# Storing the last row tile of a graph layer from two queues, 64 partitions each

## The chip, the cores and the metric

The kernel runs on one core of one Trainium2 chip. The metric is device microseconds of one execution; lower is less time. The core's engines are TensorE (PE in the profile), VectorE (DVE), ScalarE (ACT), GpSimd (POOL) and SyncE (SP), each with its own instruction queue; they meet at semaphores. A transfer is issued by SP, ScalarE or GpSimd and carried out by 16 DMA engines; a waiting engine sees its completion in a semaphore that rises by 16.

## The reference

For 2048 nodes with 256 features and one adjacency matrix that serves as both edge types, a layer with two branches (attention and graph convolution), two gates, a residual and a normalisation over the features:

```python
type_sum_a = adj_a @ x;  type_sum_b = adj_b @ x
attn_a = sigmoid(concatenate([type_sum_a, x], axis=1) @ Wa.T + ba)
attn_b = sigmoid(concatenate([type_sum_b, x], axis=1) @ Wb.T + bb)
h = x @ W_sa
scores = (h @ a_sa[0, :Hd])[:, None] + (h @ a_sa[0, Hd:])[None, :]
e = where(adj_a != 0, exp(-leaky_relu(scores, 0.01)), 0.0)
x_a = (e / (sum(e, axis=1, keepdims=True) + 1e-05)) @ h
x_b = adj_b @ (x @ W_gcnb) + b_gcnb
return layernorm(x + sigmoid(attn_a * x_a + attn_b * x_b), axis=-1)
```

## The kernel before, in words

The 2048 rows are 16 tiles of 128 rows (JT = 16), in four blocks of four tiles (NB = 4, IT = 4). A first stage forms x times the weights in split half precision. Then, block by block, TensorE sums over the 16 source tiles: adjacency times the convolution's rows into the banks gcn, exponentials times the attention's rows into the banks att. ScalarE makes the exponentials and VectorE masks them.

The rest of a block (gates, mixing, tanh, residual, mean and variance, scaling) is done for blocks 0 to 2 while TensorE sums the next block. For the last block it is done tile by tile behind TensorE's last sums: tile_steps (line 777) on VectorE, tanh_mix and tile_normalise (lines 434 and 466) on ScalarE, the power for the standard deviation on GpSimd (line 345). ScalarE writes the scaled rows of the last block's tiles 0 to 2 into x_r (line 468), where each write raises res_out. For tile 3, the kernel's tile 15, VectorE writes them in normalise_last (line 811, the instruction of line 814), which raises last_out.

The result leaves from x_r. SP's queue holds all the stores: one of 512 KB for each of the first three blocks (line 294), then, in the loop over m from 12 to 15, one of 128 KB for each tile of the last block (line 301): 128 partitions with 256 single-precision numbers each. Before each store SP waits for the write of that tile: for res_out at m = 12, 13 and 14, for last_out at m = 15. Each store raises the semaphore stored by 16. Behind the loop SP waits until stored has counted all seven stores, (NB - 1 + IT) * 16. Line 68 in the profile stands for the end of the block, where every engine drains and they meet in a barrier.

ScalarE issues no transfers. Its queue ends with tile_normalise(2), the last pass of the loop at line 475. SP and ScalarE run their queues in order, so an instruction that waits holds up what stands behind it on that engine.

Of the kernel before, what the change touches and what calls it, by code (L numbers as in the profile page):

```python
# [29 lines left out]
P = 128  # L30
# [3 lines left out]
JT = N // P  # L34
# [32 lines left out]
def graph_layer(nc, xT, xrows, adjT, w_rhs, w_small, w_saT, a_cols, b_row, gate_bias, expo, eye, out):  # L67
    with ExitStack() as ctx:
        def sb(name, shape, dt):
            return ctx.enter_context(nc.sbuf_tensor(name, shape, dt))  # L70
# [4 lines left out]
        def sem(name):  # L75
            return ctx.enter_context(nc.semaphore(name))
# [50 lines left out]
        x_r = sb("x_r", [P, JT, D], F32)  # L127
# [95 lines left out]
        res_out = sem("res_out")  # L223
        last_out = sem("last_out")
        stored = sem("stored")

        sl_dram = nc.dram_tensor("sl_dram", (JT, P), F32, kind="Internal").ap()

# [11 lines left out]
        def cols(c):  # L240
            return slice(KT * CUT[c] * P, KT * CUT[c + 1] * P)
# [28 lines left out]
        @block.sync  # L270
        def _(sp):
            for c in range(NC):
                if c == 1:
                    sp.dma_start(w_f[:], w_rhs).then_inc(w_loaded, 16)
                sp.dma_start(x_t[:, cols(c)], xT[:, cols(c)]).then_inc(x_loaded[c], 16)
            sp.dma_start(wsat[:], w_saT).then_inc(v_loaded, 16)
            sp.dma_start(acols[:], a_cols).then_inc(v_loaded, 16)
            sp.dma_start(w6[:, :, 0:4], w_small).then_inc(v_loaded, 16)
            sp.dma_start(ident[:], eye).then_inc(eye_loaded, 16)
            sp.dma_start(zbias[:], gate_bias.partition_broadcast(P)).then_inc(misc_loaded, 16)  # L280
            sp.dma_start(bg[:], b_row.partition_broadcast(P)).then_inc(misc_loaded, 16)
            sp.dma_start(halfpow[:], expo.partition_broadcast(P)).then_inc(misc_loaded, 16)
            sp.wait_ge(sl_in_rows, 1)
            sp.dma_start(sl_dram, sl_rows[:]).then_inc(sl_stored, 16)
            sp.wait_ge(sl_stored, 16)
            for half, tiles in enumerate((slice(0, IT), slice(IT, JT))):
                sp.dma_start(sl_wide[:, tiles.start * P:tiles.stop * P],
                             sl_dram[tiles, :].rearrange("t p -> (t p)").partition_broadcast(P))\
                  .then_inc(sl_ready[half], 16)
            sp.wait_ge(adj_ready, NB * NG)  # L290
            sp.dma_start(x_r[:], xrows).then_inc(rows_loaded, 16)
            with sp.Fori(0, NB - 1) as b:
                sp.wait_ge(res_out, b * IT + IT)
                sp.dma_start(out[:, bass.ds(b * IT, IT), :],
                             x_r[:, bass.ds(b * IT, IT), :]).then_inc(stored, 16)
            for m in range(JT - IT, JT):
                if m < JT - 1:
                    sp.wait_ge(res_out, m + 1)
                else:
                    sp.wait_ge(last_out, 1)  # L300
                sp.dma_start(out[:, m, :], x_r[:, m, :]).then_inc(stored, 16)
            sp.wait_ge(stored, (NB - 1 + IT) * 16)


        @block.gpsimd
# [44 lines left out]
        def _(act):  # L350
# [77 lines left out]
            def gated_gcn(b, it, gates):  # L428
                act.wait_ge(mixa_done, b * IT + it + 1)
                act.wait_ge(gate_set, gates)  # L430
                nc.scalar.activation(mix_b[:, it, :], mix_a[:, it, :], ACT.Copy,  # L431
                                     scale=gate[:, it, 1:2]).then_inc(mixb_done, 1)

            def tanh_mix(b, it):
                act.wait_ge(mixc_done, b * IT + it + 1)
                nc.scalar.activation(th[:, it, :], mix_c[:, it, :], ACT.Tanh, scale=0.5).then_inc(th_done, 1)  # L436
# [25 lines left out]
            def gate_tanh(it):  # L462
                act.wait_ge(z_set, NB + it)
                nc.scalar.activation(th_z[:, it, :], z[:, it, :], ACT.Tanh, scale=0.5).then_inc(thz_done, 1)

            def tile_normalise(it):
                act.wait_ge(norm_set, NB + it)
                nc.scalar.activation(x_r[:, (NB - 1) * IT + it, :], res[:, it, :], ACT.Identity,
                                     scale=rstd[:, it:it + 1], bias=nmr[:, it:it + 1]).then_inc(res_out, 1)
# [5 lines left out]
            for it in range(IT):  # L475
                if it == IT - 1:
                    gated_gcn(NB - 1, it, NB + it)
                if it + 1 < IT - 1:
                    gated_gcn(NB - 1, it + 1, NB + it + 1)
                tanh_mix(NB - 1, it)  # L480
                if it in GCN_BESIDE:
                    gate_tanh(GCN_BESIDE[it])
                if it >= 1:
                    tile_normalise(it - 1)


        @block.vector
# [596 lines left out]
```

## Time and profile before

| | us |
|---|---|
| median of 3 runs | 181.83 |
| lowest, highest | 181.39, 181.90 |
| the profiled execution: its time | 181.99 |
| the profiled execution: its span, first to last instruction | 179.90 |
| busy time in that span: PE, DVE, ACT, POOL | 171.9, 144.3, 118.4, 19.6 |

Times in a trace count from the first instruction of the span. The granted clock of TensorE is 0.995 over the whole span. A stretch in the tables is given as start:end in us; the DMA share is the mean busy share of the core's 16 DMA engines in it, and GB/s what they moved. "To landing" is the time from the issue of a transfer to its completion.

### The profile page before, as it was taken

The numbers are of one execution on the slowest core, as the hardware profiler recorded it, in microseconds if no ns is written. First come the engines' busy times: TensorE is split into PE (matmuls) and PEld (weight loads), VectorE is DVE, ScalarE is ACT, GpSimd is POOL, SyncE is SP. The second block draws the span as 40 slices with busy tenths as digits, with TensorE's granted clock in tenths as the row PEclk, the third lists the DMA queues.
The fourth block names the chain that finished last, engine by engine and source line by source line (L and its number), as shares of the span: only waits on it lengthen the run. The fifth ranks groups of instructions, "written<-read, shape, count | busy, mean of one in ns | idle before, by whom it ended". The sixth has DMA issues, their size and how long they took to land.

```text
span 179.9 us, 4047 instructions
## 1 busy us (share of the span) xinstructions
PE 171.9 (96%) x1463; PEld 139.8 (78%) x1463; DVE 144.3 (80%) x307; ACT 118.4 (66%) x205; POOL 19.6 (11%) x32
## 2 busy tenths in 40 slices
PE   7999999999999999999999999999999999999950
PEld 3445554788888888888888888888888888888840
DVE  1598899899996744978969779799593979999783
ACT  2285964799955629489359793990996859737340
POOL 0114300311222100000120000004000000040111
PEclk9999999999999999999999999999999999999998
DMA  5996590799999968400002000000200000003001
GB/s 158 408 192 112 92 195 6 248 196 216 209 213 214 212 134 281 189 0 2 4 0 117 0 0 0 0 0 0 116 1 4 0 4 2 0 0 120 31 30 58
DMA packets 5646, 16.92 MB, mean 94 GB/s; under 512 B 1264, under 2 KB 2048, under 8 KB 5504
## 3 DMA queue, kind: packets, MB, share of 16 engines
q0 software_dynamic: 2304, 8.39, 24.5%
q1 hardware_dynamic: 3328, 8.34, 12.8%
q8 instruction: 9, 0.15, 0.3%
q14 instruction: 5, 0.04, 0.1%
HBM read 23.01 MB, written 2.11 MB: 140 GB/s over the span
## 4 chain that ended last, share of the span: by engine, by line
PE 84%; DVE 9%; issue 2%; ACT 2%; POOL 1%; POOLq 0%; DVEq 0%
PE gcn L942 15%; PE gcn L944 15%; PE att L958 15%; PE att L952 15%; PE att L954 15%; PE att L875 3%; PE gcn L831 2%; DVE x_parts L525 2%; ACT x_parts L371 1%; PE att L845 1%; DVE r_lo L637 1%; DVE w_lo L550 1%; POOL top_x L317 1%; DVE peaks_x L536 1%; PE gcn L836 1%
## 5 line engine op out<-in xcount | busy, mean ns | idle before, releaser
L952 PE MATMUL att<-r_hi,f_hi 128*128 128x257 f16 x256 | 61.6, 273 | 0.0
L954 PE MATMUL att<-r_lo,f_hi 128*128 128x256 f16 x256 | 61.5, 272 | 0.0
L942 PE MATMUL gcn<-r_hi,adj 128*128 128x258 f16 x256 | 60.0, 273 | 0.0
L944 PE MATMUL gcn<-r_lo,adj 128*128 128x258 f16 x256 | 59.8, 273 | 0.0
L499 DVE SCALAR_TENSOR_TENSOR f<-f,cap,adj 128x512 f32<-128x512 f32 x64 | 45.0, 745 | 17.9 <-ACT f L352 16.5
L958 PE MATMUL att<-r_hi,f_lo 128*128 128x257 f16 x256 | 44.9, 273 | 0.0
L352 ACT ACTIVATE f<-sl_wide,expo_b 128x512 f32<-128x512 f32 (+1 forms) x64 | 42.5, 713 | 0.7 <-DMA sl_wide<-sl_dram 0.7
L508 DVE TENSOR_TENSOR f_lo<-f,f_hi 128x1024 f16<-128x1024 f32 x32 | 38.9, 1219 | 3.5 <-ACT f_hi L359 2.7
L359 ACT CAST f_hi<-f 128x1024 f16<-128x1024 f32 x32 | 33.1, 1035 | 10.3 <-PE att L958 6.0
L958 PEld LDWEIGHTS att<-r_hi,f_lo 128*128 128x128 f16 x256 | 24.9, 97 | 3.5 <-DVE f_lo L508 0.3
L942 PEld LDWEIGHTS gcn<-r_hi,adj 128*128 128x128 f16 (+1 forms) x256 | 24.9, 97 | 3.4
L944 PEld LDWEIGHTS gcn<-r_lo,adj 128*128 128x128 f16 (+1 forms) x256 | 25.0, 98 | 3.3
L952 PEld LDWEIGHTS att<-r_hi,f_hi 128*128 128x128 f16 x256 | 24.9, 97 | 3.4
L954 PEld LDWEIGHTS att<-r_lo,f_hi 128*128 128x128 f16 x256 | 24.9, 97 | 3.1
L342 POOL TENSOR_TENSOR rstd<-var_eps,halfpow 128x4 f32<-128x4 f32 x3 | 5.9, 1958 | 93.3 <-DVE var_eps L718 93.3
L431 ACT ACTIVATE x_t<-x_t,gate 128x256 f32<-128x256 f32 x16 | 7.0, 498 | 11.4 <-DVE gate L686 8.0
L421 ACT ACTIVATE x_r<-x_parts,nmr,rstd 128x256 f32 (+1 forms) x12 | 6.2, 589 | 9.6 <-DVE nmr L723 9.6
L308 POOL DMA_DIRECT2D adj<-in_adjT x16 | 8.9, 557 | 25.3 <-DMA adj<-in_adjT 20.2
L436 ACT ACTIVATE x_t<-x_t 128x256 f32<-128x256 f32 x16 | 6.5, 417 | 4.6 <-DVE x_t L696 4.6
L415 ACT COPY x_parts<-gcn 128x258 f32<-128x258 f32 x12 | 4.7, 389 | 6.2 <-PE att L958 6.2
L875 PE MATMUL att<-w_hi,x_parts 128*128 128x512 f16 x32 | 8.7, 379 | 0.0
L703 DVE SCALAR_TENSOR_TENSOR x_parts<-x_t,x_r 128x256 f32<-128x256 f32 x16 | 6.6, 413 | 1.0 <-ACT x_t L436 1.0
(119 smaller groups left out, 145.1 us busy)
## 6 DMA issues: line engine op xcount, KB each, us to landing
adj<-in_adjT POOLq DMA_DIRECT2D x16, 512.0 KB, 6.8
x_r<-in_xrows SPq DMA_DIRECT2D x1, 2048.0 KB, 7.7
out_dram<-x_r SPq DMA_DIRECT2D x3, 512.0 KB, 2.7
x_t<-in_xT SPq DMA_DIRECT2D x2, 512.0 KB, 6.0
sl_wide<-sl_dram SPq DMA_DIRECT2D x1, 768.0 KB, 5.1
x_t<-in_xT SPq DMA_DIRECT2D x1, 640.0 KB, 7.5
w_f<-in_w SPq DMA_DIRECT2D x1, 512.0 KB, 4.8
out_dram<-x_r SPq DMA_DIRECT2D x4, 128.0 KB, 1.8
```

The source lines that it names most:

```text
L308: pool.dma_start(adj[:, n * GJ * IB:(n + 1) * GJ * IB], adjT[:, n * GJ * IB:(n + 1) * GJ * IB]).then_inc(adj_dma[n % 4], 16)
L352: nc.scalar.activation(f_32[:, jt % SF, :], sl_wide[:, bass.ds(b * IB, IB)], ACT.Exp, bias=expo_b[:, jt:jt + 1], scale=-(1.0 - LEAK)).then ...
L359: nc.scalar.copy(f_hi[:, jt % ST:jt % ST + 2, :], f_32[:, jt % SF:jt % SF + 2, :])\
L431: nc.scalar.activation(mix_b[:, it, :], mix_a[:, it, :], ACT.Copy, scale=gate[:, it, 1:2]).then_inc(mixb_done, 1)
L499: nc.vector.scalar_tensor_tensor(out=f_32[:, jt % SF, :], in0=f_32[:, jt % SF, :], scalar=cap[:, jt:jt + 1], in1=adj[:, bass.ds((b * JT + ...
L508: nc.vector.tensor_tensor(f_lo[:, jt % ST:jt % ST + 2, :], f_32[:, jt % SF:jt % SF + 2, :], f_hi[:, jt % ST:jt % ST + 2, :], ALU.subtract) ...
L875: ins = nc.tensor.matmul(r_banks[t % len(r_banks)][:], xx[:, feats(k, t)], ww[:, k, :], start=(i == 0 and k == 0), stop=(i == end and k == ...
L942: nc.tensor.matmul(gcn[it][:, 0:GC], a, r_hi[:, jt, G0:RC], start=(jt == 0), stop=False, skip_group_check=True)
L944: return nc.tensor.matmul(gcn[it][:, 0:GC], a, r_lo[:, jt, G0:RC], start=False, stop=(jt == JT - 1), skip_group_check=True)
L952: nc.tensor.matmul(att[it][:, 0:HC], f, r_hi[:, jt, 0:HC], start=(jt == 0), stop=False, skip_group_check=True)
L954: nc.tensor.matmul(att[it][:, 0:D], f, r_lo[:, jt, 0:D], start=False, stop=False, skip_group_check=True)
L958: ins = nc.tensor.matmul(att[it][:, 0:HC], f_lo[:, jt % ST, it * P:(it + 1) * P], r_hi[:, jt, 0:HC], start=False, stop=(jt == JT - 1), ski ...
```

## The change

The store of tile 15 is cut by partitions. SP stores tiles 12, 13 and 14 in the loop as before. After the loop it waits for last_out and stores partitions 0 to 63 of tile 15, counted on stored. ScalarE waits for last_out at the end of its queue and stores partitions 64 to 127, counted on a new semaphore, stored_beside. SP's last wait for stored has the same count as before, and SP then waits for stored_beside too. P is 128 and JT is 16.

```diff
+        stored_beside = sem("stored_beside")
...
             for m in range(JT - IT, JT):
                 if m < JT - 1:
                     sp.wait_ge(res_out, m + 1)
-                else:
-                    sp.wait_ge(last_out, 1)
-                sp.dma_start(out[:, m, :], x_r[:, m, :]).then_inc(stored, 16)
+                    sp.dma_start(out[:, m, :], x_r[:, m, :]).then_inc(stored, 16)
+            sp.wait_ge(last_out, 1)
+            sp.dma_start(out[0:P // 2, JT - 1, :], x_r[0:P // 2, JT - 1, :]).then_inc(stored, 16)
             sp.wait_ge(stored, (NB - 1 + IT) * 16)
+            sp.wait_ge(stored_beside, 16)
...
                 if it >= 1:
                     tile_normalise(it - 1)
+            act.wait_ge(last_out, 1)
+            act.dma_start(out[P // 2:P, JT - 1, :], x_r[P // 2:P, JT - 1, :]).then_inc(stored_beside, 16)
```

## Rows read from the trace of the kernel before

**Rows 1.** The page: TensorE's busy time, the chain's shares by engine.

```profile
PE 171.9 (96%) x1463; PEld 139.8 (78%) x1463; DVE 144.3 (80%) x307; ACT 118.4 (66%) x205; POOL 19.6 (11%) x32
...
PE 84%; DVE 9%; issue 2%; ACT 2%; POOL 1%; POOLq 0%; DVEq 0%
```

**Rows 2.** The chain of waits, from its last pieces: start us, us, what.

```profile
173.58 0.54 POOL rstd L345
...
177.30 0.41 DVE x_r L814
```

**Rows 3.** Timeline, the last store's issue: start us, us, engine, line, operation.

```profile
177.74 0.34 SPq L301 DMA_DIRECT2D out_dram<-x_r  x1
```

**Rows 4.** Waits of SP from 177 us: total us, times, longest.

```profile
SPq L68 <- DMA out_dram<-x_r: 1.4, 1, 1.4
```

**Rows 5.** Stretches of the last store: length, busy us by engine, clock, DMA share, GB/s.

```profile
178.08:178.58 0.50, 0.00 (x0) 0.00 (x0) 0.00 (x0) 0.00 (x0) 0.00 (x0) 0.69 0.00 0
178.58:179.10 0.52, 0.00 (x0) 0.00 (x0) 0.00 (x0) 0.00 (x0) 0.00 (x0) 0.50 0.73 252
178.70:178.93 0.23, 0.00 (x0) 0.00 (x0) 0.00 (x0) 0.00 (x0) 0.00 (x0) 0.50 1.02 356
179.10:179.54 0.44, 0.00 (x0) 0.00 (x0) 0.00 (x0) 0.00 (x0) 0.00 (x0) 0.50 0.00 0
179.54:179.90 0.36, 0.00 (x0) 0.00 (x0) 0.00 (x0) 0.00 (x0) 0.00 (x0) 0.50 0.00 0
```

**Rows 6.** Timeline of SP: its longest issue, the 8 KB store, two issues in turn.

```profile
4.42 0.62 SPq L278 DMA_DIRECT2D w<-in_w_small  x1
...
29.07 0.34 SPq L284 DMA_DIRECT2D sl_dram<-sl_rows  x1
30.46 0.81 SPq L287 DMA_DIRECT2D sl_wide<-sl_dram  x2
```

**Rows 7.** Stretches after the issue of the 8 KB store.

```profile
29.41:29.90 0.49, 0.49 (x4) 0.21 (x3) 0.49 (x1) 0.42 (x1) 0.00 (x0) 1.00 0.00 0
29.90:30.00 0.10, 0.10 (x2) 0.08 (x1) 0.10 (x2) 0.00 (x0) 0.00 (x0) 1.00 0.28 57
...
30.10:30.46 0.36, 0.36 (x3) 0.20 (x2) 0.33 (x4) 0.36 (x1) 0.00 (x0) 1.00 0.00 0
```

**Rows 8.** DMA packets, 29.0 to 30.5 (8 KB store) and 177.7 to 179.7 (last store).

```profile
DMA packets 32, 0.01 MB, mean 6 GB/s; under 512 B 16, under 2 KB 32, under 8 KB 32
q1 hardware_dynamic: 32, 0.01, 2.9%
...
DMA packets 144, 0.13 MB, mean 66 GB/s; under 512 B 16, under 2 KB 144, under 8 KB 144
q1 hardware_dynamic: 144, 0.13, 19.1%
```

**Rows 9.** Timeline, VectorE and ScalarE before the end.

```profile
174.31 0.48 DVE L696 SCALAR_TENSOR_TENSOR x_t<-att,alpha,x_t 128x256 f32<-128x256 f32 x1
174.83 0.42 ACT L436 ACTIVATE x_t<-x_t 128x256 f32<-128x256 f32 x1 [0.65 <-DVE x_t L696]
175.15 0.58 ACT L468 ACTIVATE x_r<-x_parts,nmr,rstd 128x256 f32<-128x256 f32 x1
```

**Rows 10.** GpSimd's first transfer in the timeline; its queue's (q0) packets, 10.60 to 10.70.

```profile
8.87 0.86 POOL L308 DMA_DIRECT2D adj<-in_adjT  x1
...
q0 software_dynamic: 1, 0.00, 117.2%
```

**Rows 11.** SP's first issue in the timeline; the stretch of its first packets.

```profile
0.73 0.39 SPq L275 DMA_DIRECT2D x_t<-in_xT  x1
...
1.70:1.80 0.10, 0.10 (x3) 0.10 (x2) 0.00 (x0) 0.10 (x1) 0.00 (x0) 1.00 0.84 154
```

**Rows 12.** Line 68, the closing steps: ns min/median/max, first and last start us.

```profile
L68 POOLq DRAIN  x1: 1972/1972/1972, 176.7 to 176.7; - x1
L68 SPq COMPARE_BRANCH  x1: 38/38/38, 179.5 to 179.5; - x1
```

## The prediction

> **What bounds the kernel now.** I read the page from the top, the chain of waits next, then the last ten microseconds by ever narrower views. The page says that TensorE is busy for 96% of the span, and the chain gives PE 84% of it [rows 1]. That holds for the body of the kernel and says nothing of the change, which touches only what comes after the last matmul. So the stage to read is the tail. There the chain runs through VectorE and one GpSimd power and ends with line 814, the write of the last row tile. Nothing computes after that: L814 ends at 177.30 + 0.41 = 177.71 [rows 2], SP's last store is issued at 177.74 [rows 3], and the list of SP's waits has 1.4 us for the landing of that store [rows 4]. The store is the whole end of the kernel: nothing overlaps it, so what it loses or gains shows in full.
>
> I cut that end with the table of stretches: issue 0.34 us [rows 3], then [rows 5] 0.50 us in which no DMA engine moves anything, 0.52 us of packets (178.58 to 179.10), 0.44 us from the last packet until SP goes on, 0.36 us of closing steps; 2.16 in all. The reader is to see two things. In the middle of the packets, 178.70 to 178.93, the mean busy share of the 16 DMA engines is 1.02: all 16 work already for the undivided store. And the other four of the five pieces move no data.
>
> **Part by part.** Durations come from the profiled execution: span 179.90 us, time 181.99 us, so 2.09 us lie outside the span. Its time is 0.16 above the median of 181.83; I work out a difference on its rows and put it on the median.
>
> Removed: nothing that computes. For m = 12, 13 and 14 SP waits and stores as before. The 128 KB store of tile 15 becomes two of 64 KB, each of 64 partitions: one on SP, one on ScalarE behind a new wait for last_out.
>
> (a) SP's own half. Its wait ends as before, 0.03 us after L814. The issue doesn't shrink with the size: 0.34 us for the 8 KB store and 0.34 for the 128 KB one [rows 3, 6]. From issue to first packet it doesn't either: the 8 KB store is issued at 29.07 and nothing moves until 29.90, and then it does [rows 6, 7], 0.83 us; the 128 KB store needs 178.58 - 177.74 = 0.84 [rows 3, 5]. So halving takes 0 off the first 0.84 us.
>
> (b) The bytes. The last store's 144 packets took 19.1% of 16 engines' 2.0 us, which is 0.38 us per engine [rows 8]. The total of bytes stays, and so does the number of engines: even the 8 KB store of 16 partitions has 16 small packets, as many as the 128 KB store [rows 8], which I read as one completion mark from each of 16 engines. With 64 partitions I expect 16 engines for each half, 0.19 us of packets per engine and half, 0.38 together. Gain: 0 if the halves move at the same time on the same engines; 0.19 us only if each half had engines of its own, and with a share of 1.02 there are none free. I take 0.
>
> Here the Trainium skill has a rule that speaks against the change: "DMA: Bandwidth & Descriptors", section "Rules for kernel authors", says not to bother splitting a transfer into disjoint partition halves, since both spread over the same 16 engines and serialise, and that issuing from a second engine saves only issue time. The share of 1.02 agrees [rows 5]. By the rule the sum would have 0 here; by a reading in which each queue is a path of its own it would have -0.19.
>
> (c) ScalarE's half. ScalarE's last operation, the store's neighbour L468, starts at 175.15 and lasts 0.58 [rows 9]; it then has nothing to do, so the new wait stands at the end of its queue, with only its closing drain behind it, and nobody waits for ScalarE. The wait should end about 0.04 us after VectorE's write: L696 ends at 174.31 + 0.48 = 174.79 and ScalarE's L436 starts at 174.83 [rows 9]. No transfer is issued from ScalarE in this trace, so its issue must be bounded. Below: like SP's in the tail, a lag d of 0.01 us. Above, from other rows: SP's longest issue is 0.62 [rows 6], 0.28 more; two issues behind each other on one queue take 0.81 [rows 6], so a shared generator would give d of about 0.4; and GpSimd's first transfer of the program was issued at 8.87 and had its first packet only after 10.60 [rows 10], 0.89 later than SP's 0.84, d = 0.9. The lag costs only beyond the 0.19 us that the engines spend on SP's half meanwhile: the end moves by d - 0.19 where that is positive, so 0, 0.1, 0.2 and 0.7. SP's own first transfer, issued at 0.73 with packets from 1.70 on [rows 11], shows hardly any cold start, 0.97 against 0.84. ScalarE's queue is nearest to SP's rows, not GpSimd's; I take d of 0.04, cost 0.
>
> (d) The second set of completion marks. 16 more small packets, one per engine: at most 2.9% of 1.5 us = 0.04 us, the whole of an engine's work in the 8 KB store [rows 8], at least 0; I take 0.01. The 0.44 us after the last packet [rows 5] is 0.36 for the 8 KB store (30.10 to 30.46 [rows 7], where SP goes on to its next issue [rows 6]), so it goes by marks or is fixed, not by bytes: if by marks, twice the marks cost up to 0.36; if fixed, 0. I take 0.05, nearer to fixed, because SP's marks can pass while ScalarE's half still moves.
>
> (e) The added wait on SP for stored_beside: one more sequencer step, of which SP's closing branch shows one, 38 ns [rows 12]; between 0, if it passes in the shadow of the first wait's release, and twice that I take 0.04. ScalarE's closing drain then stands behind its issue, from about 178.1. It costs nothing while it ends before the landing at 179.54. GpSimd's, the nearest row, took 1.97 us [rows 12] with its power in it, which takes 0.54 [rows 2], so 1.43 behind its last operation; the same behind ScalarE's issue ends at 179.5: 0, or with all of the 1.97 in it 0.5.
>
> (f) Outside the span: a second hardware queue may have to be set up. The nearest figure is the 2.09 us of everything outside it; I allow a quarter of that, 0.5, as an upper end, an estimate; the lower one is 0, since nothing is taken away there. I take 0.
>
> Sum: 0 + 0 + 0 + 0.01 + 0.05 + 0.04 = +0.10 us. 181.83 + 0.10 = 181.93.
>
> **Rivals.** (B) Each half moves on its own path, and the store loses half of its packets' time: -0.19, with (d) and (e) -0.09, 181.74. For it: the engines reach the full share only in 0.23 of the 0.52 us. Against it: the share of 1.02 and a byte total that doesn't change. Even if the whole 0.52 us went, the gain would be 0.29%, so no mechanism here gives a gain of over 0.3%. (C) The side that is slower: ScalarE's first transfer starts as late as GpSimd's did, d = 0.9, so 0.7 from the lag and 0.1 from (d) and (e): 182.63. It decides for "slower" from d = 0.64, where d - 0.19 + 0.10 passes 0.3% of the time, 0.55 us. For it: the one cold start on another queue that the trace has [rows 10]. Against it: at that time the engines were full with SP's loads, and SP's own cold start cost about 0.1 [rows 11]. (D) The change doesn't do what it says: a store of 64 partitions uses 8 engines, the same 8 for both halves, so that each has 16 packets, 0.76 instead of 0.38: +0.38, with (d) and (e) 182.3. Against it: the 16 marks of the store with 16 partitions.
>
> **How the numbers follow.** About 0.3% (0.55 us) is what a measurement of this kernel can tell from no change. Forecast 0.80, B 0.07, C 0.08, D 0.05. All but C lie within 0.3%. Slower: most of C and the corner where the upper ends of (d), (e) and (f) meet, 0.08. Faster: no case, only scatter between runs (181.39 to 181.90), 0.03. Same: 0.89. Range: down to B without (d) and (e), 181.64, and 0.25 of scatter below it, 181.4; up through D, 182.3, and (d)'s 0.36 with the 0.2 of a shared generator, 182.4; what is left out is C and the corner above.
>
> **What would show it.** Right: a ScalarE issue within 0.1 us of SP's, first packets at 0.84 after either, DMA share near 1 for some 0.25 us, 160 packets of which 32 are small, a landing within 0.2 us of the old 179.54. Wrong: ScalarE's issue or its first packet later by more than 0.2 (step c), the packets' stretch near 0.3 us (step b, B) or over 0.8 (D), a longer gap between last packet and SP's next step (step d), the same span with another time (step f).

## The result, and the profile after

Over 22 runs of each, the median goes from 181.62 to 182.17 us, which is 0.55 apart. The ratio estimated from all the runs is 1.0036, 95% interval 1.0025 to 1.0047, so 0.65 us (0.45 to 0.85). The change makes the kernel slower: the interval lies clear of no change, and the size is about the 0.3% that the prediction named as the limit of what can be told. The forecast was +0.10.

The profiled execution took 182.36 us with a span of 180.3. Its end in the timeline (start us, us, engine, line, operation):

```profile
177.07 0.41 DVE L818 TENSOR_SCALAR x_r<-x_parts,mv,rstd 128x256 f32<-128x256 f32 x1 [0.66 <-POOL rstd L347]
177.51 0.54 SPq L302 DMA_DIRECT2D out_dram<-x_r  x1
177.52 0.58 ACTq L488 DMA_DIRECT2D out_dram<-x_r  x1
```

Both waits end within 0.01 us of each other, 0.03 to 0.04 us after the last write, as SP's did in [rows 2, 3]. But the issues take 0.54 and 0.58 us where the undivided store's took 0.34.

The same end as a table of stretches (length, busy us by engine, clock, DMA share, GB/s), which answers to [rows 5]:

```profile
177.51:178.71 1.20, 0.00 (x0) 0.00 (x0) 0.00 (x0) 0.00 (x0) 0.00 (x0) 0.61 0.00 1
178.71:178.99 0.28, 0.00 (x0) 0.00 (x0) 0.00 (x0) 0.00 (x0) 0.00 (x0) 0.50 0.75 179
178.99:179.44 0.45, 0.00 (x0) 0.00 (x0) 0.00 (x0) 0.00 (x0) 0.00 (x0) 0.50 0.72 178
179.44:179.90 0.46, 0.00 (x0) 0.00 (x0) 0.00 (x0) 0.00 (x0) 0.00 (x0) 0.50 0.00 0
179.90:180.28 0.38, 0.00 (x0) 0.00 (x0) 0.00 (x0) 0.00 (x0) 0.00 (x0) 0.50 0.00 0
```

Until the first packet 1.20 us pass instead of 0.84. The DMA view by queue shows whose packets those are: the first two lines are of 178.70 to 178.99, the next two of 178.99 to 179.00, the two after them of 178.99 to 179.17, the last three of the whole end (q1 is SP's queue, q10 ScalarE's).

```profile
DMA packets 50, 0.05 MB, mean 177 GB/s; under 512 B 0, under 2 KB 50, under 8 KB 50
q1 hardware_dynamic: 50, 0.05, 73.4%
...
DMA packets 7, 0.01 MB, mean 513 GB/s; under 512 B 2, under 2 KB 7, under 8 KB 7
q10 hardware_dynamic: 1, 0.00, 28.8%
...
q10 hardware_dynamic: 32, 0.03, 62.0%
q1 hardware_dynamic: 30, 0.01, 37.1%
...
DMA packets 160, 0.13 MB, mean 55 GB/s; under 512 B 32, under 2 KB 160, under 8 KB 160
q1 hardware_dynamic: 80, 0.07, 11.7%
q10 hardware_dynamic: 80, 0.07, 10.8%
```

ScalarE's packets begin at 178.99, 1.47 us after its issue and 0.28 behind SP's. There are 160 packets, 32 of them small, against 144 and 16 [rows 8]; their work, 11.7% and 10.8% of 16 engines' 2.4 us, is 0.28 and 0.26 us per engine, 0.54 together against 0.38 before [rows 8]. ScalarE's first packet falls in the same 0.01 us as the first two of SP's small packets, which the prediction reads as completion marks; there was none before.

So the end can be read as one sum from the first issue to the end of the span: 2.16 us before (0.84 to the first packet, 0.52 of packets, 0.44 until SP goes on, 0.36 of closing), 2.77 now (1.20, 0.28, 0.45, 0.46, 0.38). The difference of 0.61 is the whole result; time less span is 182.36 - 180.28 = 2.08, against 2.09. I use this stretch for the experiments, because it is finer than the runs' times: the last matmul ended between 172.8 and 173.8 us in the profiles that follow, in a part of the program where nothing was changed.

### The profile page after: what moved, and what is told of

Read it like the earlier page. It is cut to its first block, busy times and chain, and to the rows that moved or that the text cites. A ratio compares the mean times of both kernels' runs of the same rounds, so it can differ in the third digit from the quotient of the medians.

```text
span 180.3 us, 4049 instructions
## 1 busy us (share of the span) xinstructions
PE 171.6 (95%) x1463; PEld 139.8 (78%) x1463; DVE 144.3 (80%) x307; ACT 118.4 (66%) x205; POOL 19.6 (11%) x32
## 4 chain that ended last, share of the span: by engine, by line
PE 83%; DVE 9%; issue 2%; ACT 2%; POOL 1%; POOLq 0%; DVEq 0%
PE gcn L946 15%; PE gcn L948 15%; PE att L962 15%; PE att L956 15%; PE att L958 15%; PE att L879 3%; PE gcn L835 2%; DVE x_parts L529 2%; ACT x_parts L373 1%; DVE r_lo L641 1%; PE att L849 1%; DVE w_lo L554 1%; POOL top_x L319 1%; DVE peaks_x L540 1%; PE gcn L840 1%
```

## The experiments

Three theories stood at first. T: two issues at the same moment on SP and ScalarE hold each other up. R: ScalarE's queue is slow, or cold, by itself. S: each transfer has a fixed price, so any split costs. Edits are shown against the changed kernel; in x5 and x8 the lines shown stand in place of SP's loop over m and of both half stores. The counts that SP waits for at the end fit the stores of each kernel; those lines aren't shown. x2, x5 and x8 store tile 15 whole and look at stores of earlier tiles, which are hidden: later work goes on beside them, so they don't set the end. Those three ran once each, and only their traces are read. The results for the stores of tile 15 are in one table, x10's in its own section; "first packet" counts from the transfer's own issue, "to the end" from the first issue of tile 15 to the end of the span, and the ratio is to the kernel before with its 95% interval.

| kernel | stores of tile 15 | issue us | first packet us | to the end us | ratio |
|---|---|---|---|---|---|
| before | SP 128 rows | 0.34 | 0.84 | 2.16 | 1 |
| the change | SP 64, ScalarE 64 | 0.54, 0.58 | 1.20, 1.47 | 2.77 | 1.0036 (1.0025 to 1.0047) |
| x1 | SP 64, then 64 | 0.54, 0.60 | 1.19, 1.24 | 3.12 | 1.0060 (1.0038 to 1.0081) |
| x3 | ScalarE 128 | 0.38 | 0.88 | 2.26 | 1.0009 (0.9994 to 1.0024) |
| x4 | the change, ScalarE used before | 0.54, 0.58 | 1.19, 1.48 | 2.77 | 1.0038 (1.0023 to 1.0053) |
| x6 | column halves, SP and ScalarE | 0.34, 0.38 | 0.83, 1.02 | 2.23 | 1.0007 (0.9992 to 1.0022) |
| x7 | column halves, SP in turn | 0.34, 0.43 | 0.83, 0.93 | 2.47 | 1.0023 (1.0006 to 1.0040) |
| x9 | SP 96, ScalarE 32 | 0.34, 0.41 | 0.83, 1.19 | 2.40 | 1.0008 (0.9992 to 1.0024) |
| x11 | SP 64 alone, the rest left out | 0.54 | 1.18 | 2.43 | 1.0018 (1.0001 to 1.0035) |
| x12 | ScalarE 64 alone, the rest left out | 0.58 | 1.23 | 2.52 | 1.0010 (0.9992 to 1.0029) |

### Both partition halves on SP (x1)

```diff
             sp.dma_start(out[0:P // 2, JT - 1, :], x_r[0:P // 2, JT - 1, :]).then_inc(stored, 16)
+            sp.dma_start(out[P // 2:P, JT - 1, :], x_r[P // 2:P, JT - 1, :]).then_inc(stored_beside, 16)
...
-            act.wait_ge(last_out, 1)
-            act.dma_start(out[P // 2:P, JT - 1, :], x_r[P // 2:P, JT - 1, :]).then_inc(stored_beside, 16)
```

> Both halves of tile 15 are issued by SP, one behind the other; ScalarE issues nothing. Theory T (two issues at the same moment on SP and ScalarE hold each other up: 0.54 and 0.58 us of issue instead of 0.34, first packets 1.20 and 1.48 us after issue instead of 0.84): here the issues stand in turn, so each takes 0.34, the second starts 0.37 after the first and has its first packet 0.84 later, 1.21 after the first issue; the time is 0.2 to 0.35 us over the kernel before, less than the change's 0.55. Rival R (ScalarE's queue is slow or cold by itself): the same here, since ScalarE isn't used. Rival S (the split itself costs, since each transfer has a fixed price on the path behind the queues): the second half starts its packets as late as in the change, about 1.4 to 1.5 us after the first issue, and the time is 0.5 over the kernel before.

Timeline and stretches of this run:

```profile
177.13 0.54 SPq L302 DMA_DIRECT2D out_dram<-x_r  x1
177.71 0.60 SPq L303 DMA_DIRECT2D out_dram<-x_r  x1
```

```profile
177.13:178.32 1.19, 0.00 (x0) 0.00 (x0) 0.00 (x0) 0.00 (x0) 0.00 (x0) 0.50 0.00 0
178.32:178.79 0.47, 0.00 (x0) 0.00 (x0) 0.00 (x0) 0.00 (x0) 0.00 (x0) 0.50 0.58 140
178.79:178.95 0.16, 0.00 (x0) 0.00 (x0) 0.00 (x0) 0.00 (x0) 0.00 (x0) 0.50 0.00 0
178.95:179.42 0.47, 0.00 (x0) 0.00 (x0) 0.00 (x0) 0.00 (x0) 0.00 (x0) 0.50 0.59 140
```

T and R both fail: ScalarE issues nothing, the halves stand in turn, and each is as slow to start as in the change. The second starts 1.24 us after its own issue, with 0.16 us between the halves in which no engine moves anything. S has the second half's packets at 1.4 to 1.5 us from the first issue, where they come at 1.82, and gives no reason why the first half, which has nothing in front of it, should be late.

### ScalarE's queue with whole tiles, early and last (x2, x3, x4)

Tile 14 whole on ScalarE, tile 15 whole on SP:

```diff
-                if m < JT - 1:
+                if m < JT - 2:
...
-            act.wait_ge(last_out, 1)
-            act.dma_start(out[P // 2:P, JT - 1, :], x_r[P // 2:P, JT - 1, :]).then_inc(stored_beside, 16)
+            act.wait_ge(res_out, JT - 1)
+            act.dma_start(out[:, JT - 2, :], x_r[:, JT - 2, :]).then_inc(stored_beside, 16)
```

> Tile 14 is stored whole by ScalarE, tile 15 whole by SP; the two issues are 2 us apart. Theory T: ScalarE's issue takes 0.34 and its first packet comes 0.84 after it, like SP's, and the end is that of the kernel before (2.19 us from the end of the last write to the end of the span). Rival R: ScalarE's issue takes over 0.5 and its first packet comes 1.2 to 1.5 us after issue, though nothing else is issued beside it; the end stays that of the kernel before since this store is hidden. Rival S: as T.

Timeline and stretches, ScalarE's store:

```profile
175.54 0.38 ACTq L488 DMA_DIRECT2D out_dram<-x_r  x1
```

```profile
175.54:176.42 0.88, 0.00 (x0) 0.00 (x0) 0.78 (x4) 0.00 (x0) 0.00 (x0) 1.00 0.00 0
176.42:176.94 0.52, 0.00 (x0) 0.00 (x0) 0.00 (x0) 0.00 (x0) 0.44 (x1) 1.00 0.74 252
```

ScalarE's first transfer of the program starts in 0.88 us, 0.04 more than SP's, and its packets take the same 0.52 us [rows 5]. There is no cold start. As the last store it is the same, where ScalarE stores tile 15 whole and SP the others:

```diff
-            sp.wait_ge(last_out, 1)
-            sp.dma_start(out[0:P // 2, JT - 1, :], x_r[0:P // 2, JT - 1, :]).then_inc(stored, 16)
...
-            act.dma_start(out[P // 2:P, JT - 1, :], x_r[P // 2:P, JT - 1, :]).then_inc(stored_beside, 16)
+            act.dma_start(out[:, JT - 1, :], x_r[:, JT - 1, :]).then_inc(stored_beside, 16)
```

> Tile 15 is stored whole by ScalarE, its first and only transfer; SP stores the others. Theory T: the end is that of the kernel before, within 0.1 us (ScalarE's issue 0.34, first packet 0.84 after it). Rival R: the end is 0.3 to 0.6 us later, as in the change. Rival S: as T.

The ratio is 1.0009, the end 0.10 us later. And with the queue used 2 us earlier, by tile 14 ahead of ScalarE's half of tile 15, the change's slowness stays:

```diff
+            act.wait_ge(res_out, JT - 1)
+            act.dma_start(out[:, JT - 2, :], x_r[:, JT - 2, :]).then_inc(stored_beside, 16)
             act.wait_ge(last_out, 1)
             act.dma_start(out[P // 2:P, JT - 1, :], x_r[P // 2:P, JT - 1, :]).then_inc(stored_beside, 16)
```

> The change, with tile 14 stored by ScalarE too, so that ScalarE's queue has carried a transfer 2 us before its half of tile 15. Theory T: as the change, 0.5 to 0.65 us over the kernel before, both issues at 0.5 to 0.6 us, first packets at 1.2 and 1.5. Rival R in its cold form: ScalarE's second transfer is quick, first packets at 0.84 to 0.9, and the time is within 0.15 us of the kernel before. Rival S: as T.

Issues of 0.54 and 0.58, 2.77 us to the end, ratio 1.0038: R is out.

### Which shapes are slow (x5, x8)

What the slow stores have in common is 64 partitions. So a new theory, P: a store of 64 partitions starts late by itself. Hidden stores of other shapes, tile 15 whole on SP:

```diff
+            for m, cut in ((JT - 4, 16), (JT - 3, 32)):
+                sp.wait_ge(res_out, m + 1)
+                for rows in (slice(0, cut), slice(cut, P)):
+                    sp.dma_start(out[rows, m, :], x_r[rows, m, :]).then_inc(stored, 16)
...
+            act.wait_ge(res_out, JT - 1)
+            for rows in (slice(0, P // 2), slice(P // 2, P)):
+                act.dma_start(out[rows, JT - 2, :], x_r[rows, JT - 2, :]).then_inc(stored_beside, 16)
```

> Hidden stores of other shapes, all 2 us or more before the end: SP stores tile 12 as 16 and 112 partitions and tile 13 as 32 and 96, ScalarE stores tile 14 as 64 and 64, SP stores tile 15 whole. Theory P (a store of 64 partitions is slow to start by itself, on whichever queue and with nothing beside it, because of its number of partitions: 0.54 us of issue and 1.2 us to the first packet instead of 0.34 and 0.84): ScalarE's halves, alone here, take 0.55 to 0.6 us of issue each and 1.2 us to the first packet, and among 16, 32, 96 and 112 partitions some are as slow and some as quick as 128. Theory T (two issues at the same moment hold each other up) is left with nothing to explain here: every issue 0.34 to 0.38, every first packet of a first store 0.84 to 0.9. Rival L (the fewer bytes, the slower to start) puts 16 and 32 at 0.54 and more, and 96 and 112 near 0.34. The end of the span is that of the kernel before under all.

Timeline, in the order 16, 112, 32, 96 partitions on SP, then 64 and 64 on ScalarE; then the stretch from ScalarE's first issue on:

```profile
169.53 0.35 SPq L300 DMA_DIRECT2D out_dram<-x_r  x1
169.94 0.41 SPq L300 DMA_DIRECT2D out_dram<-x_r  x1
172.63 0.32 SPq L300 DMA_DIRECT2D out_dram<-x_r  x1
173.00 0.42 SPq L300 DMA_DIRECT2D out_dram<-x_r  x1
175.69 0.58 ACTq L489 DMA_DIRECT2D out_dram<-x_r  x1
176.31 0.60 ACTq L489 DMA_DIRECT2D out_dram<-x_r  x1
```

```profile
176.27:176.92 0.65, 0.00 (x0) 0.00 (x0) 0.26 (x2) 0.00 (x0) 0.27 (x1) 0.50 0.00 0
176.92:177.02 0.10, 0.00 (x0) 0.00 (x0) 0.00 (x0) 0.00 (x0) 0.10 (x1) 0.50 0.50 133
```

The second fence's first packets are at 176.92, 1.23 us after an issue that had no other beside it, so T isn't needed for the late start. Smaller and larger stores are quick; the second issue of a pair has 0.41 to 0.42, near the 0.43 of x7. It isn't the fewer bytes, either. A second set of shapes asked what about 64 it is: 48 and 80 partitions; 32, 64 from partition 32 on, and 32; and on ScalarE 64 partitions by 128 columns, twice, then 64 by 256.

```diff
+            for m, cuts in ((JT - 4, (0, 48, P)), (JT - 3, (0, 32, 96, P))):
+                sp.wait_ge(res_out, m + 1)
+                for low, high in zip(cuts, cuts[1:]):
+                    sp.dma_start(out[low:high, m, :], x_r[low:high, m, :]).then_inc(stored, 16)
...
+            for rows, cs in ((slice(0, 64), slice(0, 128)), (slice(0, 64), slice(128, 256)), (slice(64, P), slice(0, D))):
+                act.dma_start(out[rows, JT - 2, cs], x_r[rows, JT - 2, cs]).then_inc(stored_beside, 16)
```

> Hidden stores of further shapes: SP stores tile 12 as 48 and 80 partitions and tile 13 as 32, 64 (partitions 32 to 95) and 32; ScalarE stores tile 14 as 64 partitions by 128 columns twice (partitions 0 to 63) and 64 partitions by 256 columns; SP stores tile 15 whole. Theory P64 (the number 64 of partitions alone makes a store slow to start, since 16, 32, 96, 112 and 128 are not): the 64 from partition 32 on and all three of tile 14 take 0.54 to 0.6 us of issue, 48 and 80 take 0.33 to 0.43. Rival H (a store is slow when its rows are an aligned half of the partitions, 0 to 63 or 64 to 127): the 64 from partition 32 on is quick. Rival B4 (it is slow when an engine's share is 4 KB, four rows of 1 KB): the stores of 64 partitions by 128 columns, 2 KB a share, are quick.

Timeline, in that order:

```profile
169.17 0.35 SPq L300 DMA_DIRECT2D out_dram<-x_r  x1
169.58 0.42 SPq L300 DMA_DIRECT2D out_dram<-x_r  x1
172.27 0.32 SPq L300 DMA_DIRECT2D out_dram<-x_r  x1
172.63 0.61 SPq L300 DMA_DIRECT2D out_dram<-x_r  x1
173.29 0.58 SPq L300 DMA_DIRECT2D out_dram<-x_r  x1
175.33 0.58 ACTq L489 DMA_DIRECT2D out_dram<-x_r  x1
175.95 0.61 ACTq L489 DMA_DIRECT2D out_dram<-x_r  x1
176.59 0.62 ACTq L489 DMA_DIRECT2D out_dram<-x_r  x1
```

48 and 80 are quick. All four of 64 partitions are slow, at either alignment and at half the row length: of the properties tried it is the number of partitions. The first of ScalarE's three has nothing ahead of it, and the 64 on SP stands behind a quick store, where the second issues above took 0.41 to 0.42. One line was not expected: the 32 behind the 64 takes 0.58, where 32 at the head of a tile takes 0.32.

### Other cuts at the same place (x6, x7, x9)

Columns instead of partitions, on both queues at the same moment and then on SP in turn:

```diff
-            sp.dma_start(out[0:P // 2, JT - 1, :], x_r[0:P // 2, JT - 1, :]).then_inc(stored, 16)
+            sp.dma_start(out[:, JT - 1, 0:D // 2], x_r[:, JT - 1, 0:D // 2]).then_inc(stored, 16)
...
-            act.dma_start(out[P // 2:P, JT - 1, :], x_r[P // 2:P, JT - 1, :]).then_inc(stored_beside, 16)
+            act.dma_start(out[:, JT - 1, D // 2:D], x_r[:, JT - 1, D // 2:D]).then_inc(stored_beside, 16)
```

> Tile 15 is cut by columns instead: SP stores columns 0 to 127 of all 128 partitions, ScalarE columns 128 to 255, at the same moment; 64 KB each as in the change. Theory P: both issues take 0.34 to 0.4 us and the first packets come 0.84 to 0.9 us after, ScalarE's perhaps up to 0.3 later, so that the time is 0 to 0.25 us over the kernel before. Theory T: issues of 0.54 and 0.58 and first packets at 1.2 and 1.5 as in the change, 0.5 us or more over the kernel before. Rival L: as T.

Timeline, and the DMA view of 178.28 to 178.96 (first line) and 178.96 to 179.36 (the others):

```profile
177.94 0.34 SPq L302 DMA_DIRECT2D out_dram<-x_r  x1
177.94 0.38 ACTq L488 DMA_DIRECT2D out_dram<-x_r  x1
```

```profile
q1 hardware_dynamic: 90, 0.05, 22.1%
...
q10 hardware_dynamic: 144, 0.07, 54.7%
q1 hardware_dynamic: 54, 0.02, 17.2%
```

The same bytes, the same two queues, the same moment, and the price of the split in the trace falls from 0.61 to 0.07 us; only the shape differs. By the runs' times it is 0.13 us (-0.15 to 0.40), which can't be told from 0. What is left of T is in the last fence: ScalarE's packets start 1.02 us after its issue, 0.14 later than the 0.88 of a whole tile alone.

For both column halves on SP the second line stands behind the first, and ScalarE's two lines are gone:

```diff
+            sp.dma_start(out[:, JT - 1, D // 2:D], x_r[:, JT - 1, D // 2:D]).then_inc(stored_beside, 16)
...
-            act.wait_ge(last_out, 1)
-            act.dma_start(out[:, JT - 1, D // 2:D], x_r[:, JT - 1, D // 2:D]).then_inc(stored_beside, 16)
```

> Both column halves of tile 15 (128 partitions, 128 columns each) are issued by SP in turn. It differs from the run with both partition halves on SP in the shape alone. Theory P: issues of 0.34 each, 0.37 apart, first packets 0.84 and 1.21 us after the first issue, the time 0.1 to 0.3 us over the kernel before. Rival L or a price of the splitting itself: 0.54 and 0.6, first packets at 1.2 and 1.8, the time 0.9 to 1.1 us over the kernel before, as with the partition halves on SP.

2.47 us to the end against 3.12 with partition halves on SP. The trace's 0.31 more than before is at the upper edge of what theory P expected, and the runs' times have 0.42 (0.11 to 0.73): the second issue takes 0.43 instead of 0.34, and its packets come 1.31 us after the first issue instead of 1.21. So a split has some price by itself, as S says, but a small one beside the 0.96 of the partition halves on SP. A cut by partitions that avoids 64:

```diff
-            sp.dma_start(out[0:P // 2, JT - 1, :], x_r[0:P // 2, JT - 1, :]).then_inc(stored, 16)
+            sp.dma_start(out[0:96, JT - 1, :], x_r[0:96, JT - 1, :]).then_inc(stored, 16)
...
-            act.dma_start(out[P // 2:P, JT - 1, :], x_r[P // 2:P, JT - 1, :]).then_inc(stored_beside, 16)
+            act.dma_start(out[96:P, JT - 1, :], x_r[96:P, JT - 1, :]).then_inc(stored_beside, 16)
```

> The change with another cut: SP stores partitions 0 to 95 of tile 15, ScalarE 96 to 127, at the same moment. Under P64 and H both issues are quick (0.34 to 0.42 us), first packets 0.84 to 0.9 us after issue on SP and up to 0.2 later on ScalarE, and the time is within 0.2 us of the kernel before, against 0.55 for the change. If splitting by partitions over two queues costs by itself, whatever the cut, it is 0.4 or more over the kernel before.

```profile
178.05 0.34 SPq L302 DMA_DIRECT2D out_dram<-x_r  x1
178.05 0.41 ACTq L488 DMA_DIRECT2D out_dram<-x_r  x1
```

Both issues are quick and the ratio is 1.0008, as expected; but ScalarE's packets come 0.35 behind SP's, more than the 0.2 expected, and the trace has 0.24 us more to the end. So two issues at the same moment do hold ScalarE's start back, by 0.14 (columns) to 0.31 us over the 0.88 of a whole tile alone. That delay is there with each cut tried, and the runs' times alone don't show it.

The traces say when the delay ends. In the change, in x4, x6 and x9 ScalarE's first packet starts within 0.03 us of SP's first completion mark, so when a first engine has done its share of SP's data. That fits packets of the second store standing behind those of the first on the same engines; no run tests it by itself.

### Each half alone (x11, x12)

The change without ScalarE's half, then without SP's; what is left of the tile is not stored.

```diff
-            sp.wait_ge(stored_beside, 16)
...
-            act.wait_ge(last_out, 1)
-            act.dma_start(out[P // 2:P, JT - 1, :], x_r[P // 2:P, JT - 1, :]).then_inc(stored_beside, 16)
```

> The change without ScalarE's half: partitions 64 to 127 of tile 15 are not stored. What is left is SP's store of 64 partitions, with nothing beside it and half the bytes of the kernel before. P64: issue 0.54, first packet 1.20 after it, packets 0.46; the stretch from the end of the last write to the end of the span is 2.45 to 2.55 us against 2.18 before and 2.79 with the change, so the time is 0.25 to 0.4 us over the kernel before although half the tile is left out. If two issues at the same moment were needed for the slow start: 2.0 to 2.1, 0.1 to 0.2 us under the kernel before.

```diff
-            sp.wait_ge(last_out, 1)
-            sp.dma_start(out[0:P // 2, JT - 1, :], x_r[0:P // 2, JT - 1, :]).then_inc(stored, 16)
```

> The change without SP's half: partitions 0 to 63 of tile 15 are not stored, ScalarE's 64 partitions have the path for themselves. P64: issue 0.58, first packet 1.24 after it as for the hidden half stored by ScalarE alone, the stretch from last write to end 2.5 to 2.6 us; the time 0.3 to 0.4 us over the kernel before. What the change has above this (2.79) is then what the two halves cost each other, 0.2 to 0.3 us. If the halves cost each other nothing: 2.75 to 2.8, as the change.

Stretches, SP's half alone (first fence) and ScalarE's (second):

```profile
177.06:178.24 1.18, 0.00 (x0) 0.00 (x0) 0.00 (x0) 0.00 (x0) 0.00 (x0) 0.50 0.00 0
178.24:178.70 0.46, 0.00 (x0) 0.00 (x0) 0.00 (x0) 0.00 (x0) 0.00 (x0) 0.50 0.59 143
178.70:179.11 0.41, 0.00 (x0) 0.00 (x0) 0.00 (x0) 0.00 (x0) 0.00 (x0) 0.50 0.00 0
```

```profile
177.79:179.02 1.23, 0.00 (x0) 0.00 (x0) 0.00 (x0) 0.00 (x0) 0.00 (x0) 0.71 0.00 0
179.02:179.47 0.45, 0.00 (x0) 0.00 (x0) 0.00 (x0) 0.00 (x0) 0.00 (x0) 0.50 0.61 146
179.47:179.93 0.46, 0.00 (x0) 0.00 (x0) 0.00 (x0) 0.00 (x0) 0.00 (x0) 0.50 0.00 0
```

Half the tile, alone, ends 0.27 us (SP) and 0.36 us (ScalarE) later than the whole tile from SP. The runs' times give 0.33 (0.02 to 0.64) and 0.18 (-0.15 to 0.53); the second is below the 0.3 to 0.4 expected and can't be told from 0, so that ScalarE's half alone is slower rests on its trace.

The packets of 64 partitions take 0.46 us, hardly less than the 0.52 of 128. A share of 0.59 over 0.46 us is 0.27 us of work for each engine, where half of the undivided store's 0.38 [rows 8] would be 0.19. Here the alignment does count. The 64 partitions from 32 on, in x8, started as late as the others, but moved in 0.34 us at a share of 0.57, which is the 0.19:

```profile
173.90:174.24 0.34, 0.00 (x0) 0.00 (x0) 0.34 (x1) 0.00 (x0) 0.00 (x0) 1.00 0.57 193
```

So a store of partitions 0 to 63 or 64 to 127 has two prices: a late start, which all stores of 64 partitions share, and longer packets, which the 64 from partition 32 on do not have. What causes either is not shown.

### A version meant to gain (x10)

VectorE writes tile 15 in two column halves, and each is stored when it is written:

```diff
-                nc.vector.tensor_scalar(x_r[:, JT - 1, :], res[:, it, :], mv[:, it, 0:1], rstd[:, it:it + 1],
-                                        ALU.subtract, ALU.mult).then_inc(last_out, 1)
+                for cs in (slice(0, D // 2), slice(D // 2, D)):
+                    nc.vector.tensor_scalar(x_r[:, JT - 1, cs], res[:, it, cs], mv[:, it, 0:1], rstd[:, it:it + 1],
+                                            ALU.subtract, ALU.mult).then_inc(last_out, 1)
```

with the column stores above, ScalarE's behind last_out at 2.

> A version that may gain: VectorE writes tile 15 in two column halves; SP stores the first as soon as it is written, ScalarE the second. Two writes of 128 columns take some 0.06 to 0.1 us more than one of 256; the second half's store is 64 KB, moves 0.12 to 0.2 us quicker than the whole tile's, and ScalarE's issue then comes 0.2 us behind SP's, so that it should find the path free. Sum: -0.15 to +0.05 us against the kernel before. If ScalarE's transfer has a lag of its own whatever is beside it, +0.1 to +0.2.

```profile
176.77 0.60 DVE L819 TENSOR_SCALAR x_r<-x_parts,mv,rstd 128x128 f32<-128x128 f32 x2 [0.66 <-POOL rstd L347]
177.14 0.34 SPq L302 DMA_DIRECT2D out_dram<-x_r  x1
177.40 0.38 ACTq L488 DMA_DIRECT2D out_dram<-x_r  x1
```

The ratio is 1.0000 (0.9985 to 1.0015). The two writes take 0.60 us instead of 0.41, twice the extra that I had allowed, and the end comes 2.68 us after the first write begins, against 2.60 before: no gain. ScalarE's issue, 0.26 us behind SP's, has its first packet after 0.90, 0.02 more than a whole tile's alone, so the delay beside SP's store is gone there.

## Why the prediction went as it did

The measured time lies in the range and the sign is that of the sum, but the size isn't: +0.61 in the trace against +0.10. That the time lies in the range is in good part luck. The range reached up to 182.4 by D and by marks that cost 0.36, and neither happened. It was also built on the median of 181.83 from three runs, where 22 runs have 181.62; 0.65 on 181.83 would have been 182.48, outside. ScalarE's half ends last, and its path from issue to end is the sum of what the runs show one by one: 0.04 for ScalarE's queue (x2, x3: 0.88 for 0.84), 0.35 for the 64 partitions (x12: 1.23 for 0.88; x11 the same on SP, 1.18 for 0.84), 0.24 for SP's store beside it (1.47 for 1.23), -0.07 for the packets (0.45 for 0.52), and 0.04 to 0.05 for the wait's end and the closing steps. Together 0.6. The same 0.6 by stages: 0.36 until SP's late first packet, 0.21 because the packets of the two halves, largely one behind the other, take 0.73 us (0.28 and 0.45) instead of 0.52, and 0.04 behind them.

- Step (a) is the one that failed. It said that halving takes nothing off the 0.84 us, on the strength of a store of 16 partitions and one of 128, and never considered that halving could add. Both rows were read rightly; x5 and x8 show the sizes on either side of 64 quick too. But the start isn't a smooth function of the size, 64 is slow, and no store of before had that shape. Measured, the halves had their first packets 1.20 and 1.47 us after their issues, where "0.84 after either" had been named as the sign of being right. The bound belonged in (a): SP's longest issue of 0.62 [rows 6] was used for ScalarE alone.
- Step (b) held in its gain of 0, not in its work. A share of 0.75 while only SP's half moved needs more than 8 engines, and there are 32 small packets, 16 for each half; that puts rival D out. The packets took 0.73 us in all, where B had expected less than 0.52; that puts B out. But the 0.19 us per engine and half was 0.28 and 0.26: the bytes were halved, the packets' time wasn't (x8 and x11 above). By the Trainium skill's rule ("DMA: Bandwidth & Descriptors", "Rules for kernel authors") the sum had 0 here. The advice not to bother with partition halves is right by the measurement, and its reason, that the halves serialise on shared engines, agrees with ScalarE's first packet at SP's first mark. It explains why nothing is gained, but not the late start of 0.36: halves by columns share the engines too and cost 0.07.
- Step (c): the wait ended as early as expected, the two issues 0.01 us apart, and the cold start of rival C doesn't exist (x2, x4). C gave a price of about the right size, 0.7 from a late start on ScalarE, by a mechanism that the runs refute. A shared path to the first packet was in the bounds, at d of 0.4, a cost of 0.2, and was left out of the sum. Measured, ScalarE's first packet is 0.28 us behind SP's, for which d - 0.19 gives 0.1; counted from SP's first packet the packets ended 0.21 later, because ScalarE's half moved for 0.45 us where the rule had counted on 0.52 - 0.19 = 0.33.
- Step (d) and (e): 0.10 was taken. From last packet to SP's next step it is 0.46 against 0.44, and closing is 0.38 against 0.36 in the table. x12 has the 0.46 with one half's marks, so the second set of marks (d) costs nothing that can be seen; x11 has 0.41 with one wait less. Whether the rest goes with the wait (e) can't be told from differences of 0.02 to 0.05 in single traces. ScalarE's drain took 0.62 us from 178.1 on and ended before the landing.
- Step (f): 0, as taken.
- The chances: 0.08 for slower by over 0.3% was too little. The measured 0.36% has an interval on both sides of that bound.

## What to carry to other kernels

When a transfer is cut, its new shape needs a row of its own; two sizes that agree say nothing of a third. If a last store must be cut here, a cut by columns or at another number of partitions than 64 costs less, though no cut tried gained anything. Read issue, first packet, packets and landing apart, since a store of this size spends most of its 1.8 us in the parts that bytes don't set. A queue that has not been used before needn't be feared: ScalarE's first transfer started within 0.05 us of SP's.

## What the runs showed of the hardware

- Stores of 64 partitions took 0.54 to 0.58 us to issue and 1.18 to 1.24 to the first packet when nothing was ahead of or beside them; 16, 32, 48 and 128 took 0.32 to 0.40 and 0.82 to 0.90. Behind another store on the same queue, 64 partitions issued in 0.60 to 0.62; 80, 96 and 112 in 0.41 to 0.42; 96 as a first in 0.34. Why 64 is slow is open: neither counts close to 64 nor loads were tried.
- The packets of partitions 0 to 63 or 64 to 127 (1 KB rows) kept an engine busy for 0.27 us, as a store alone; those of 32 to 95 for 0.19, half of the 0.38 of all 128.
- A store of 32 partitions behind one of 64 on the same queue took 0.58 us to issue, against 0.32 in front.
- Issued within 0.01 us of SP's, ScalarE's first packet comes 0.14 us (columns) or 0.31 (32 beside 96) later than a whole tile's alone, and 0.24 (64 beside 64) later than that half's alone; issued 0.26 behind SP's, the columns come 0.02 later. In the four runs with both issues together it comes within 0.03 us of SP's first completion mark.
